# Row maxima taken over two PSUM banks at a time, and a ring of two banks for the transposed scores

## The edit

The maxima go through four banks as two units of two; one reduction covers both banks of a unit (the last of a pair only 128 columns), and one count is kept for each unit instead of each chunk. The first matmul of a unit waits until the unit two before it is reduced. The transposed scores have two banks. The work that VectorE puts between reductions keeps its order, at places counted in units: the scaling after the first unit, the row of maxima after the second, the copy of outputs after the fifth.

```diff
-ST_BANKS, MAX_BANKS, PROB_SLOTS = 3, 3, 8
+ST_BANKS, MAX_BANKS, PROB_SLOTS = 2, 4, 8
+MAXIMA = (NC + 1) // 2
...
-        mx1 = sb("mx1", [128, 2, NC])
+        mx1 = sb("mx1", [128, 2, MAXIMA])
...
-                if k >= MAX_BANKS:
-                    pe.wait_ge(ready("part_max"), k - MAX_BANKS + 1)
-                bank = k % MAX_BANKS
+                u = MAXIMA * hp + n // 2
+                if n % 2 == 0 and u >= 2:
+                    pe.wait_ge(ready("part_max"), u - 1)
+                bank = 2 * (u % 2) + n % 2
...
-                    pe.wait_ge(ready("part_max"), NC * PAIRS)
+                    pe.wait_ge(ready("part_max"), MAXIMA * PAIRS)
...
-                for n, (_, w) in enumerate(CHUNKS):
-                    k = NC * hp + n
-                    ve.wait_ge(ready("max_scores"), k + 1)
-                    ve.tensor_reduce(mx1[:, b, n:n + 1], PS[:, k % MAX_BANKS, 0:w], X, ALU.max).then_inc(ready("part_max"), 1)
+                for n in range(MAXIMA):
+                    ve.wait_ge(ready("max_scores"), NC * hp + min(2 * n + 2, NC))
+                    two = 2 * ((MAXIMA * hp + n) % 2)
+                    scores = PS[:, two:two + 2, :].rearrange("p b c -> p (b c)")[:, 0:min(1024, S - 1024 * n)]
+                    ve.tensor_reduce(mx1[:, b, n:n + 1], scores, X, ALU.max).then_inc(ready("part_max"), 1)
                     if n == 0 and hp >= 3:
                         output_rows(hp - 3)
-                    if n == 3 and hp >= 2:
+                    if n == 1 and hp >= 2:
                         max_row(hp - 1)
-                    if n == 8 and hp >= 2:
+                    if n == 4 and hp >= 2:
                         keep_output(hp - 2)
 
-                ve.wait_ge(ready("part_max"), NC * (hp + 1))
+                ve.wait_ge(ready("part_max"), MAXIMA * (hp + 1))
```

## What the kernel has to compute

```python
B, S, E = hidden_states.shape               # 1, 64, 128
K = key_value_states.shape[1]               # 6272
q = (hidden_states @ Wq).reshape(B, S, H, D).transpose(0, 2, 1, 3)
kv = (key_value_states @ Wkv).reshape(B, K, 2, H, D)
k, v = kv[:, :, 0].transpose(0, 2, 1, 3), kv[:, :, 1].transpose(0, 2, 1, 3)
scores = jnp.einsum('bhsd,bhkd->bhsk', q, k) + bias
attn = jax.nn.softmax(scores.astype(jnp.float32), axis=-1)
out = jnp.einsum('bhsk,bhkd->bshd', attn, v).reshape(B, S, E)
return out @ Wo
```

## The kernel as it stood

| | |
|---|---|
| time, median of 3 runs | 215.39 us (215.22 to 217.59) |
| the profiled execution: time, span | 214.59 us, 212.5 us |
| TensorE matmul, busy | 191.7 us (90%) |
| VectorE, busy | 139.6 us (66%) |
| ScalarE, busy | 98.2 us (46%) |
| chain that ended last | TensorE 45%, VectorE 26%, issue 11% |
| reductions L1223 | 104, 62.6 us busy |
| exponentials L923 | 104, 53.2 us busy |

### Profiler output for the unedited kernel

One profiled execution on the slowest core, in us unless ns is written; L12 is line 12 of the kernel. 1 busy time (PEld: TensorE's weight loads), 2 busy tenths in 40 slices (PEclk: granted clock), 3 DMA queues, 4 the chain that ended last, 5 costly groups with the idle time before them and its releaser, 6 DMA issues.

```text
span 212.5 us, 5403 instructions
## 1 busy us (share of the span) xinstructions
PE 191.7 (90%) x2232; PEld 122.1 (57%) x2232; DVE 139.6 (66%) x370; ACT 98.2 (46%) x205; POOL 24.3 (11%) x32
## 2 busy tenths in 40 slices
PE   7999979777769979799999999999999998888994
PEld 2435754425454956357686767676767873344373
DVE  2485445795582656989898989898985124754831
ACT  2246204637734544027575756666667560200840
POOL 3060002642462320000000000000000001001000
PEclk9999999999996999859999999999999999999999
DMA  6999996144753743767599968970000000000000
GB/s 228 403 330 340 345 432 241 31 166 174 170 185 131 163 166 123 223 181 200 163 354 253 219 153 258 393 319 3 3 2 3 3 3 0 0 0 3 0 0 6
DMA packets 15215, 33.83 MB, mean 159 GB/s; under 512 B 1992, under 2 KB 8456, under 8 KB 14409
## 3 DMA queue, kind: packets, MB, share of 16 engines
q1 hardware_dynamic: 14614, 32.23, 48.3%
q10 hardware_dynamic: 578, 1.27, 1.7%
HBM read 28.64 MB, written 4.85 MB: 158 GB/s over the span
## 4 chain that ended last, share of the span: by engine, by line
PE 45%; DVE 26%; issue 11%; SPq 7%; DMA 5%; ACT 4%; POOL 1%; POOLq 0%; DVEq 0%; ACTq 0%
DVE mx L1223 10%; PE PS L679 9%; PE PS L667 9%; PE PS L640 7%; SPq L252 6%; DMA ctxN<-ctx_n_dram 5%; PE PS L413 2%; PE PS L806 2%; DVE bias_tiles L994 2%; PE PS L408 1%; PE PS L570 1%; SPq L250 1%; PE PS L670 1%; PE PS L695 1%; ACT k_parts L846 1%
## 5 line engine op out<-in xcount | busy, mean ns | idle before, releaser
L923 ACT ACTIVATE f<-PS 128x512 f32<-128x512 f32 (+1 forms) x104 | 53.2, 573 | 35.5 <-PE PS L667 34.9
L1223 DVE TENSOR_REDUCE mx<-PS 128x1 f32<-128x512 f32 (+1 forms) x104 | 62.6, 651 | 7.1 <-PE PS L640 6.0
L679 PE MATMUL PS<-f,v_ones 128*17 128x128 f32 x784 | 27.5, 274 | 0.1
L679 PEld LDWEIGHTS PS<-f,v_ones 128*17 128x17 f32 x784 | 20.2, 97 | 4.6 <-issue 3.2
L667 PE MATMUL PS<-q_stacked,ctxN 99*128 99x128 bf16 x196 | 21.0, 225 | 1.0 <-DVE q_stacked L1203 0.8
L640 PE MATMUL PS<-ctxN,q_stacked 96*128 96x512 bf16 (+1 forms) x52 | 19.9, 406 | 1.5 <-DVE mx L1223 1.2
L667 PE MATMUL PS<-q_stacked,k_parts 99*128 99x128 bf16 x196 | 20.1, 219 | 0.8 <-DVE q_stacked L1203 0.5
L322 POOL TENSOR_TENSOR rstd<-vareps,first_sb 64x1 f32<-64x1 f32 x6 | 3.3, 545 | 142.7 <-DVE vareps L362 141.3
L667 PEld LDWEIGHTS PS<-q_stacked,ctxN 99*128 99x128 bf16 x196 | 14.2, 100 | 8.1 <-issue 3.6
L640 PE MATMUL PS<-k_parts,q_stacked 96*128 96x512 bf16 (+1 forms) x52 | 18.8, 369 | 0.0
L413 PE MATMUL PS<-weight_sb,ctxT 128*128 128x128 f32 x98 | 15.6, 292 | 3.1 <-DVE bias_tiles L994 2.8
(11 more groups left out here) (263 smaller groups left out, 276.6 us busy)
## 6 DMA issues: line engine op xcount, KB each, us to landing
f<-f_dram SPq DMA_DIRECT2D x2, 2048.0 KB, 12.8
ctxT<-ctx_t_dram SPq DMA_DIRECT2D x5, 512.0 KB, 7.2
ctxN<-ctx_n_dram SPq DMA_DIRECT2D x5, 512.0 KB, 10.2
ctxT<-up_dram SPq DMA_DIRECT2D x2, 1024.0 KB, 7.1
scratch<-down_dram SPq DMA_DIRECT2D x2, 1024.0 KB, 9.3
k_rows<-k_parts SPq DMA_DIRECT2D x3, 640.0 KB
k_parts<-k_rows SPq DMA_DIRECT2D x12, 144.0 KB
k_rows<-k_parts SPq DMA_DIRECT2D x3, 512.0 KB
```

Source lines behind the costliest of these rows:

```text
L679: mm = pe.matmul(PS[32 * i:32 * i + 17, 6 + hp % 2, 0:128], VX[:, 4 * g + i, hp, :], Pr[:, k % PROB_SLOTS, i * 128:i * 128 + 128], start=( ...
L923: ac.activation(Pr[:, k % PROB_SLOTS, 0:w], PS[:, MAX_BANKS + k % ST_BANKS, 0:w], ACT.Exp).then_inc(ready("probs"), 1)
L1223: ve.tensor_reduce(mx1[:, b, n:n + 1], PS[:, k % MAX_BANKS, 0:w], X, ALU.max).then_inc(ready("part_max"), 1)
```

## A guess before measuring

The prediction took in-order TensorE to bound the score stage; 5.5 us (copy), 2 us (row) and 1.5 us (two score banks) made about +9, taken as +7.5 for overlap, giving 223 us, range 217.5 to 228 us.

## Timing with the edit

The kernel now needs 5.5% more time.

The changed kernel takes 228.05 us (median of four runs, 226.18 to 231.23); the kernel before takes 216.49 us in the runs beside it (215.22 to 219.87). The ratio is 1.0547, with a 95% interval of 1.0487 to 1.0608: slower, by more than was forecast. The profiled execution took 227.13 us, its span is 225.0 us. Medians here are of all runs and ratios of the fast ones, as every kernel's runs differ in a spell at a lower granted clock, which was longer in the profiles of the third and fourth experiment. In the profiles the spell ends before about 105 us: pairs of heads are compared behind it, where the granted clock is 1.00, while lengths that begin at the first row of maxima hold 4 to 7 us of it.

A forecast was written before the change was run, and what follows sets the result against it.

The forecast's parts named there:

- TensorE sets the pace, and VectorE's saving is off the path: Score stage: TensorE busy 11.83 of 12 us; merged reductions save VectorE 0.1 to 0.2 us per chunk pair, nearly all off-path.
- The copy of outputs behind chunks 8 and 9: TensorE waits about 0.9 us ahead of its transposing matmul for the later copy, in six pairs: about 5.5 us.
- The row of maxima behind chunks 2 and 3: The next pair's row comes after a whole unit, an estimated 0.3 us later for each of six pairs: 2 us.
- Two score banks: TensorE's 0.44 us steps meet 0.52 us exponentials, hidden before by the third bank: 0.1 us in some batches, 1.5 us together.
- The cut from +9 to +7.5 for waits that overlap: Over the summed waits: some overlap, so the sum of about +9 us was taken as +7.5 us.
- The counter-case named: VectorE runs ahead, hiding the copy's wait; shorter reductions remove short waits at pair starts: 214 us; no separate chance given.

The follow-up runs named there:

- the third and fourth experiment: Changed kernel, row of maxima copied one unit earlier: 228.42 us, ratio 1.0498; changed kernel, row and copy of outputs both one unit earlier: 224.03 us, ratio 1.0251.

## Afterwards

### Why the prediction missed its size and was right on the direction

The main cause is the placement of two small VectorE copies behind whole units of two chunks. TensorE works in order, sets the pace of this stage (11.83 of 12 us busy before) and waited for both. With the copy of the outputs and the copy of the row of maxima each one unit earlier, and the maxima still over two banks, a pair of heads took 10.75 us instead of 11.74, and the stage from the first row of maxima to the last value products 88.0 us instead of 93.6: 5.6 of the 10.3 us that it had lost. The second cause is the third bank of the score ring, the banks that the transposed scores take in turn: taking it away from the kernel before, and nothing else, made the stage 87.3 us instead of 83.3, that is 4.0 us.

Point by point:

- **TensorE sets the pace, and VectorE's saving is off the path: right.** VectorE's reductions fell by only 2.2 us, its idle time ahead of them rose by 10.6 us, and TensorE fell to 10.98 of 12 us. With both copies one unit earlier, a pair took the same 10.75 us as with two score banks and reductions of single chunks, so the saving gave the time nothing. It was also smaller than the 0.1 to 0.2 us forecast for each pair of chunks: 2.2 us over 48 of them is 0.05 us. The forecast took the mean length of a record, 682 ns, for what a reduction costs; records of reductions in a run overlap, and the same row's busy time, 27.3 us for 43, is 635 ns each.
- **The copy of outputs behind chunks 8 and 9, forecast at 0.9 us for each of six pairs, 5.5 us: right in mechanism, too large by itself.** Moving it one unit earlier gave 0.65 us a pair and 3.9 us in the stage. The forecast set the copy's end against TensorE's arrival in the old trace. From chunk 9's matmul to the value products it now takes 0.89 us more, as forecast, but 0.24 us of this is already lost to the score ring ahead of the wait for the copy.
- **The row of maxima behind chunks 2 and 3, forecast at 0.3 us a pair, 2 us: right.** Moving it gave 0.33 us a pair and 2.0 us in the stage.
- **Two score banks, forecast at 0.1 us in some batches, 1.5 us in all: the step that failed.** Alone they cost 0.40 us in each of five pairs, 0.9 us in the one after them, where the maxima run out, and 1.0 us in the last, where TensorE makes no maxima between its scores: 4.0 us in all. The forecast set steps of 0.44 us against exponentials of 0.52, but counted neither every batch nor the last pairs. There, at the end of the changed kernel, TensorE stood 0.47 us ahead of the last scores.
- **The cut from +9 to +7.5 for waits that overlap: about what the copy and the score ring share.** The 0.24 us of six pairs are 1.4 us; the copy's 5.5 us less the cut of 1.5 are 4.0 us, and 3.9 were measured. That the size agrees is partly luck, as the forecast named no pair of waits and had no number for the overlap. Nothing more overlaps: over a pair, what the copy and the row gave back and what the score ring costs alone add up to 1.38 us of 1.39.
- **The start was left out.** From the first maxima matmul to the first row it takes 11.8 us instead of 10.4. The ring of the maxima is filled with four chunks of the second pair instead of three before the first row is turned (L653 before, L655 after):

```profile
90.39 0.16 DVE L1240 TENSOR_TENSOR nm_parts<-nm,nm_parts 128x1 bf16<-128x1 f32 x1
...
90.93 0.26 PE L653 MATMUL PS<-bconst_sb,nm_parts 128*3 128x128 bf16 x1
```

```profile
91.49 0.16 DVE L1243 TENSOR_TENSOR nm_parts<-nm,nm_parts 128x1 bf16<-128x1 f32 x1
...
91.65 1.49 PE L642 MATMUL PS<-ctxN,q_stacked 96*128 96x512 bf16 x3
...
93.07 0.27 PE L655 MATMUL PS<-bconst_sb,nm_parts 128*3 128x128 bf16 x1
```

With the change VectorE had the parts of the row at 91.65 us, but three matmuls of maxima (1.49 us at a granted clock of 0.50, which is the level of 1.2 GHz) ran first, and the turn began 1.42 us after the parts; before, it was 0.38 us. With two score banks and the maxima in single chunks the stretch stayed at 10.5 us. With units of two banks it was 11.8 us in three profiles (as changed, with the row moved, with both moved) and 11.0 us in the one with the copy moved alone, where the granted clock fell to 0.50 about 2 us later in the stretch. So the 1.4 us come with the units, and are less where the clock falls later; no run changed the order of these matmuls alone.

The sum by measured parts is 3.9 (copy) + 2.0 (row) + 4.0 (score ring) + 1.4 (start) = 11.3 us, against 11.6 us between the medians. The forecast had 5.5 + 2 + 1.5 - 1.5 = 7.5. The copy less the cut, and the row, came to 5.9 us where 6.0 were forecast; the score ring was 2.5 us too small, and the 1.4 us of the start were missing. A further 1.1 us of the 5 us by which the time came out above the 223 us forecast is the kernel before itself, at 216.49 us in these runs against the 215.39 us that the forecast started from. The measured time lies just above the forecast's range of 217.5 to 228 us.

The counter-case named, that VectorE would run ahead and hide the copy's wait, and that shorter reductions would take off the waits at each pair's start, did not come. VectorE had time to spare, but a unit's reduction cannot begin before its second chunk, so it stood idle 0.96 us ahead of chunks 8 and 9 and finished later with less work; and TensorE's waits for the row rose from 0.9 to 3.7 us.

### What to carry to other kernels

When an engine's steps are merged into larger units, list everything that was placed between the small steps and ask who waits for each: the later start of the unit delays all of it, and an in-order engine that sets the pace pays, though the merged engine has time to spare. Move such items one unit earlier in the same change; here that gave back 0.99 of the 1.39 us that a pair had lost. A bank taken from one ring to feed another has its own price, best measured by taking it away alone: here 0.40 us a pair from steps of 0.44 us against exponentials of 0.52, and 0.9 to 1.0 us in the last two pairs, where the other work between the steps had run out.

### What the hardware showed that was not expected

One reduction over two banks was hardly shorter than two reductions back to back. In the stage a reduction of 512 columns took 0.62 us in a run of four (2.48 us) and 0.68 to 0.69 us where it stood alone; one of 1,024 took 1.22 to 1.23 us. A pair of chunks thus saved 0.02 us in a run and some 0.15 us only where both would have stood alone. The Trainium skill, page "VectorE: DVE Perf Modes", section "The TRN2 errata — SBUF-src ops pay a fixed extra latency per instruction", has 120 cycles plus one for each element for PSUM sources at 0.96 GHz; the saving estimated from it is 0.125 us for a pair of chunks. The trace agrees with that for reductions that stand alone and not for those in a run, and here the measurement decides.

Moving the copy gave back 0.65 us a pair of heads where the waits on it showed 0.38 us: from the last maxima matmul ahead of the wait to the value products behind it takes 1.09 us with the wait and 0.44 us without, as the records of these matmuls overlap where there is no wait. A wait in the trace was not the whole of what its cause cost. Moving the row gave back 0.33 us where its waits showed 0.6, as TensorE then waited 0.28 us there for the score ring instead.
